# Reordered opening of a projection, and a merge stage that keeps its first rows on chip, in a one-core transformer block

## The chip, the cores and the metric

The kernel runs on one core of a Trainium2 chip. What counts is the device time of one execution in microseconds (us). Five engines work side by side, each on its own list of instructions in order, and they wait for one another on semaphores: TensorE (PE; PEld is its weight load), VectorE (DVE), ScalarE (ACT), GpSimd (POOL) and SyncE (SP). DMAs are issued from SP and, in the merge stage, from ACT. Times below are counted from the start of the span.

## The reference

For x of 4 x 1024 x 512, with `mod = silu(c) @ wmod` split into six vectors sa, ca, ga, sb, cb, gb for each batch element:

```
ga, gb = sign * max(|.|, 0.25)
h = layernorm(x) * (1 + ca) + sa
q, k, v = h Wq^T, h Wk^T, h Wv^T ;  rotary on q, k ;  16 heads of 32
x = x + ga * (softmax(causal(q k^T / sqrt(32))) v) Wo^T
h = layernorm(x) * (1 + cb) + sb
x = x + gb * ((silu(h Wg^T) * (h Wu^T)) Wd^T)          # 2048 inner columns
```

Everything is float32. Each float32 operand of a product is split into a high part that TensorE's fast format holds (`hi`, a copy on ACT) and the remainder (`lo`, a subtraction on DVE or POOL), and a product is three passes: hi*hi, hi*lo, lo*hi (`PASSES`, L43).

## The kernel before

The 4096 rows are eight tiles of 512 rows (t = 0 to 7; `i, u` with t = 2i + u in the projection), a tile is four subtiles of 128 rows (s), and the 512 columns are four blocks of 128 (k). Four stages follow each other, each a block of five engine programs: `project`, `attend`, `merge`, `mlp`. All engines meet at the end of a block. The order inside a block is written out by hand; there is no planner. Waits are semaphore counts.

**Projection** (`project`, L171). Of a tile: DVE takes statistics and normalises (`layernorm`, L333, with `rstds` on POOL, L432, in between), TensorE turns it (`turn`, L554), DVE scales and shifts it into `hf` (`modulated`, L347), ACT copies the high part and DVE subtracts the low part (`split`, L481 and L355). TensorE then runs four rotary pairs n = 0 to 3 (`rotary_pair`, L563: n = 0, 1 with the q weights, n = 2, 3 with the k weights, 24 matmuls each) and four value products (`value`, L577, 12 matmuls each). Of each pair DVE makes four products with cosine and sine (`rope`, L361), POOL adds them (`rotate`, L439), ACT copies the high part and POOL subtracts the low part (`r_split`, L488 and L447), SP stores both. There are two pair buffers and two product buffers, so pair n + 2 waits for rope n, and rope n + 2 for rotate n. In steady state (`tile`) the next tile is turned and split between the pairs of the current one. The opening is different: tile 0 is prepared whole, and the three weight matrices are copied on ACT (`weight_hi`, L517) and subtracted (`weight_lo`, L248) on POOL for q and k and on DVE for v. TensorE waits for all of tile 0's low parts before its first pair (L591). From there all eight tiles run `tile`, in a loop over i but for the last two.

**Merge** (`merge`, L1130). For tile t: TensorE multiplies by Wo (`project_out`, 48 matmuls), DVE multiplies by the gate (`gated`, L1219), POOL adds x (`residual`, L1264), DVE takes statistics (`stat`, `aggregate`), POOL forms scale and shift (`rstds`, L1270), ACT normalises (L1313), TensorE turns (L1188), ACT scales and shifts into `hf` (`modulated`, L1321), SP stores hf to memory. TensorE's order is project_out(t + 1), turn(t). ACT also copies and DVE subtracts the operand parts of a later tile (`ct_hi`, `ct_lo`). Into this the start of the next stage is woven: the rows of tiles 0 and 1 are loaded back from memory (`load_first_rows`, L1503), combined with each other on DVE (`combine`, L1525, four subtractions) and split in six steps, `rows_hi` on ACT (L1556) and `rows_lo` on POOL (L1567); the first two sets of weights are loaded, summed on DVE (`weight_sums`, L1456) and split in four groups each (`weight_hi`, L1479, `weight_lo`, L1495). The tables at L1254, L1282, L1283 and L1344 say after which tile or subtile each step runs. At the end TensorE runs six of the next stage's products with the last tile's work between them (L1200 to L1211).

**MLP** (`mlp`): a seven-product scheme for the gate and up products of two tiles at a time (`Feed`, `product`, L1575), then the down product.

Of the kernel before, what the change touches and what calls it, by code (L numbers as in the profile page):

```python
# [24 lines left out]
P = 128  # L25
# [145 lines left out]
def project(nc, top, x, wqkv, cT, wmod, cos, sin, ident_d, mask_d, q_d, k_d, v_d, gates, modc):  # L171
# [12 lines left out]
    with ExitStack() as ctx:  # L184
# [138 lines left out]
        def _(dve):  # L323
# [9 lines left out]
            def layernorm(i, u):  # L333
                t = i * 2 + u
                dve.wait_ge(x_in[u], (i + 1) * DMA)
                for s in range(SUB):
                    nc.vector.bn_stats(st[:, s], xt[u][:, s]).then_inc(stats, 1)
                dve.wait_ge(stats, (t + 1) * SUB)
                dve.sem_inc(stats_seen, 1)
                for s in range(SUB):  # L340
                    nc.vector.bn_aggr(mv[:, s], st[:, s]).then_inc(aggr, 1)
                dve.wait_ge(rstd_done, t + 1)
# [84 lines left out]
        def _(pool):  # L427
# [34 lines left out]
            for m in range(2):  # L462
                weight_lo(pool, nc.gpsimd, m)
# [10 lines left out]
        def _(act):  # L474
# [68 lines left out]
            with act.Fori(0, NT // 2 - 1) as i:  # L543
                for u in range(2):
                    tile(i, u, False)
# [5 lines left out]
        def _(pe):  # L551
# [52 lines left out]

            def last_tile(i, u):
# [47 lines left out]
            with pe.Fori(0, NT // 2 - 1) as i:  # L653
                for u in range(2):
                    tile(i, u)
# [473 lines left out]
def merge(nc, top, to_come, banks, feed, x, ctx_d, x1_d, h_d, modc):  # L1129
# [4 lines left out]
    with ExitStack() as ctx:  # L1134
# [32 lines left out]
        def _(sp):  # L1167
            for t in range(NT):
# [7 lines left out]
                sp.wait_ge(hf_done, (t + 1) * KT)  # L1176
                sp.dma_start(h_t[t], hf[u][:]).then_inc(h_stored[u], DMA)

        @block.tensor
        def _(pe):  # L1180
# [27 lines left out]
            turn(LAST)  # L1208
            pe.wait_ge(y_done, LAST * SUB + 4)
            feed.product(pe, 0, 1, 1, banks, True)  # L1210
            feed.product(pe, 0, 0, 4, banks, True)  # L1211

        @block.vector
        def _(dve):
# [25 lines left out]

            def following(t):
                for s in range(SUB):
# [9 lines left out]
            for t in range(LAST):  # L1252
                following(t + 1)
                for n in {3: (1, 3), 4: (2,), 5: (4,)}.get(t, ()):  # L1254
                    feed.combine(dve, 0, n, feed.first_raw, True)
                if t == 5:
                    feed.weight_sums(dve, 0, 0, sums_place[:, 0], True)
            feed.weight_sums(dve, 0, 1, sums_place[:, 1], True)

        @block.gpsimd  # L1260
        def _(pool):
# [20 lines left out]
            ROWS_AFTER = {(3, 0): (0,), (4, 0): (1,), (4, 1): (2,), (5, 0): (3,), (5, 1): (4,), (6, 1): (5,)}  # L1282
            GROUPS_AFTER = {(6, 0): (0, 1), (6, 1): (2, 3)}  # L1283
# [19 lines left out]
        def _(act):  # L1303
# [17 lines left out]
            def modulated(t):  # L1321
                if t >= 2:
                    act.wait_ge(h_stored[t % 2], t // 2 * DMA)
                for k in range(KT):
                    act.wait_ge(turn_done, t * KT + k + 1)
                    nc.scalar.activation(hf[t % 2][:, k], turned[:, k], ACT.Identity, bias=modc[:, 2, t // 2, k:k + 1],
                                         scale=modc[:, 3, t // 2, k:k + 1]).then_inc(hf_done, 1)

            ct_load(2)
            for t in range(LAST):  # L1330
# [41 lines left out]
class Feed:  # L1372
# [21 lines left out]
    def __init__(self, nc, ctx, h_d, w_guT, third, hidden):  # L1394
# [19 lines left out]
        self.rows_in, self.w_in = sem("rows_in"), [sem(f"w_in{n}") for n in range(2)]  # L1414
        self.summed, self.w_hi_done, self.w_lo_done = sem("summed"), sem("w_hi"), sem("w_lo")
# [87 lines left out]
    def load_first_rows(self, engine, u):  # L1503

        for k in range(2):
            engine.dma_start(self.first_raw[:, k, u], self.h_t[u, :, k]).then_inc(self.rows_in, DMA)

# [13 lines left out]
    def rows_loaded(self, engine, b, k, first):  # L1521

        engine.wait_ge(self.rows_in, 4 * DMA if first else (2 * b + k + 1) * 2 * DMA)
# [82 lines left out]
def mlp(nc, banks, feed, w_downT, gates, x1_d, out):  # L1606
# [4 lines left out]
    with ExitStack() as ctx:  # L1611
# [44 lines left out]
        def _(sp):  # L1656
# [14 lines left out]
            def pair(b, first, last):  # L1671
# [11 lines left out]
                if first:  # L1683
                    for n in range(2):
                        sp.wait_ge(feed.x1_stored[n], B * DMA)
                        sp.wait_ge(feed.h_stored[n], B * DMA)
# [62 lines left out]
        def _(act):  # L1749
# [8 lines left out]
            def snapshot(b, j, part, first):  # L1758
                if first and part == 0 and j == 1:
                    for stored_part in (feed.x1_stored[1], feed.h_stored[0]):  # L1760
                        act.wait_ge(stored_part, B * DMA)
# [215 lines left out]
```

## Time and profile before

| what | value |
|---|---|
| median of three runs | 2075.59 us (2074.71 to 2075.96) |
| the profiled execution, its own time | 2075.32 us |
| its span, first to last instruction | 2073.4 us |
| TensorE busy | 1997.0 us, 96% of the span |
| DVE, ACT, POOL busy | 59%, 46%, 51% |
| mean granted TensorE clock | 0.988 of full speed |

The span is 1.9 us shorter than the time of the same execution; a saving in the span is one in the time. TensorE's idle time is the span less its busy time, about 76 us, and the question for any change is which of these gaps it closes and which it opens.

### The profile page before, as it was taken

To read this page: it belongs to the slowest core of one execution; us is meant where nothing else is said; L and a number is where in the kernel's file an instruction comes from. 1 tells how busy PE (TensorE), PEld (TensorE's weight loads), DVE (VectorE), ACT (ScalarE), POOL (GpSimd) and SP (SyncE) were. 2 spreads that over 40 slices of the span, in tenths; PEclk is the share of its full clock that TensorE was granted. 3 is DMA by queue.
4 is the path that set the end of the run, shared out by engine and by line. 5 is a ranking of instruction groups with operands and counts; after the bars stand their busy time and mean duration, and the time that the engine had idled before them with its cause. 6 is when DMAs were issued, how large, how long until landed. Compare 5 with 4: busy or idle time off the path is not lost. (4 is left out here: it accounts for less than half of the span.)

```text
span 2073.4 us, 31691 instructions
## 1 busy us (share of the span) xinstructions
PE 1997.0 (96%) x10676; PEld 1464.3 (71%) x10676; DVE 1223.5 (59%) x1906; ACT 954.0 (46%) x1770; POOL 1055.1 (51%) x769
## 2 busy tenths in 40 slices
PE   5999998999999999999977999999999999999998
PEld 4888875555555555554865888888888888888886
DVE  6666665777776777773653455544555546445522
ACT  2222213555564655565554554345443554345522
POOL 4666553433543443445584546745476455654524
PEclk9999998999999999999999999999999999999999
DMA  7545549545446435312962212422123311422112
GB/s 286 193 172 193 172 164 247 119 103 131 96 95 133 103 83 116 100 52 71 327 232 101 67 51 77 132 67 67 62 87 99 96 51 56 137 77 71 41 46 107
DMA packets 168134, 242.79 MB, mean 117 GB/s; under 512 B 8720, under 2 KB 100144, under 8 KB 163888
## 3 DMA queue, kind: packets, MB, share of 16 engines
q1 hardware_dynamic: 161552, 231.37, 38.0%
q10 hardware_dynamic: 6432, 9.47, 1.3%
q8 instruction: 88, 1.44, 0.3%
q14 instruction: 62, 0.51, 0.1%
HBM read 164.77 MB, written 75.51 MB: 116 GB/s over the span
## 5 line engine op out<-in xcount | busy, mean ns | idle before, releaser
L1047 ACT ACTIVATE attend_probs<-attend_trans 128x512 f32<-128x512 f32 (+3 forms) x768 | 336.0, 492 | 260.6 <-PE attend_trans L890 257.8
L131 DVE TENSOR_REDUCE top_maxima<-attend_score 128x1 f32<-128x384 f32 (+3 forms) x330 | 196.8, 633 | 94.2 <-PE attend_score L122 94.1
L1089 POOL TENSOR_SCALAR_AFFINE_SELECT attend_probs<-attend_probs 128x512 f32<-128x512 f32 x128 | 81.5, 637 | 269.4 <-ACT attend_probs L1047 269.4
L131 DVE TENSOR_REDUCE top_first<-attend_score 128x1 f32<-128x512 f32 x240 | 155.3, 685 | 34.4 <-PE attend_score L116 33.9
L906 PE MATMUL attend_acc<-attend_probs,attend_vs 128*32 128x512 f32 (+3 forms) x1536 | 165.1, 502 | 1.1 <-POOL attend_probs L1089 0.7
L1499 POOL TENSOR_TENSOR feed_w1l<-mlp_sums,feed_w1h 128x768 fp32r<-128x768 f32 (+1 forms) x62 | 81.5, 1314 | 121.3 <-ACT feed_w1h L1493 121.3
L1499 POOL TENSOR_TENSOR feed_w0l<-mlp_sums,feed_w0h 128x768 fp32r<-128x768 f32 (+1 forms) x62 | 80.1, 1291 | 123.0 <-ACT feed_w0h L1493 123.0
L1594 PE MATMUL mlp_banks<-feed_rows_h,feed_w1h 128*128 128x512 f32 x448 | 138.2, 390 | 4.5 <-POOL feed_w1l L1499 2.8
L1594 PE MATMUL mlp_banks<-feed_rows_h,feed_w0h 128*128 128x512 f32 x448 | 138.8, 391 | 2.6 <-ACT mlp_hidden L1603 1.7
L1594 PE MATMUL mlp_banks<-feed_rows_h,feed_w0l 128*128 128x512 f32 x448 | 138.4, 390 | 0.0
L1594 PE MATMUL mlp_banks<-feed_rows_l,feed_w0h 128*128 128x512 f32 x448 | 138.4, 390 | 0.0
L1594 PE MATMUL mlp_banks<-feed_rows_h,feed_w1l 128*128 128x512 f32 x448 | 138.2, 390 | 0.0
L1594 PE MATMUL mlp_banks<-feed_rows_l,feed_w1h 128*128 128x512 f32 x448 | 137.9, 389 | 0.0
L1110 POOL TENSOR_TENSOR top_v_out<-attend_probs 128x2048 f32<-128x2048 f32 x16 | 73.5, 4594 | 94.9 <-ACT attend_probs L1047 94.9
L1829 DVE TENSOR_TENSOR mlp_third<-mlp_banks,mlp_third 128x512 f32<-128x512 f32 x64 | 44.2, 691 | 121.4 <-ACT mlp_third L1603 121.4
L1752 ACT ACTIVATE mlp_hidden<-mlp_hidden 128x512 f32<-128x512 f32 x64 | 40.4, 632 | 139.4 <-DVE mlp_hidden L1825 139.4
L1594 PEld LDWEIGHTS mlp_banks<-feed_rows_h,feed_w1h 128*128 128x128 f32 x448 | 83.9, 188 | 23.2 <-issue 4.2
L1727 PE MATMUL mlp_banks<-mlp_wd1h,mlp_hid1h 128*128 128x512 f32 x256 | 99.9, 390 | 0.0
L1727 PE MATMUL mlp_banks<-mlp_wd1h,mlp_hid1l 128*128 128x512 f32 x256 | 99.6, 389 | 0.0
L1727 PE MATMUL mlp_banks<-mlp_wd1l,mlp_hid1h 128*128 128x512 f32 x256 | 99.6, 389 | 0.0
L1727 PE MATMUL mlp_banks<-mlp_wd0h,mlp_hid0l 128*128 128x512 f32 x256 | 99.6, 389 | 0.0
L1727 PE MATMUL mlp_banks<-mlp_wd0h,mlp_hid0h 128*128 128x512 f32 x256 | 99.6, 389 | 0.0
(227 smaller groups left out, 4954.5 us busy)
## 6 DMA issues: line engine op xcount, KB each, us to landing
feed_raw<-w_guT SPq DMA_DIRECT2D x62, 512.0 KB, 4.5
mlp_wd_raw<-w_downT SPq DMA_DIRECT2D x64, 256.0 KB, 2.8
project_xt<-x SPq DMA_DIRECT2D x8, 1024.0 KB, 6.4
q_hi<-project_r_hi SPq DMA_DIRECT2D x16, 512.0 KB, 2.8
q_lo<-project_r_lo SPq DMA_DIRECT2D x16, 512.0 KB, 3.7
k_hi<-project_r_hi SPq DMA_DIRECT2D x16, 512.0 KB, 2.8
k_lo<-project_r_lo SPq DMA_DIRECT2D x16, 512.0 KB, 3.7
v<-top_v_out SPq DMA_DIRECT2D x32, 256.0 KB, 3.8
```

The source lines that it names most:

```text
L131: self.nc.vector.reduce_max(to, scored, AX.X).then_inc(self.unit_read, 1)
L906: last = nc.tensor.matmul(acc[i * DK:(i + 1) * DK, 0, off:], vs[g][:, j, i * DK:(i + 1) * DK], probs[s % BUFS][:, i, off:], start=j == 0, ...
L1047: nc.scalar.activation(probs[s % BUFS][:, i, off:], trans[:, (s * HG + i) % RING, off:], ACT.Exp, scale=SCALE).then_inc(exp_done, 1)
L1089: nc.gpsimd.affine_select(block_, block_, [[0, HG], [1, P]], ALU.is_ge, 0.0, base=0, channel_multiplier=-1).then_inc(masked, 1)
L1110: nc.gpsimd.tensor_tensor(total[:], so_far[:], probs[s % BUFS][:], ALU.add).then_inc(added, 1)
L1499: self.nc.gpsimd.tensor_tensor(lo, source, raw(hi), ALU.subtract).then_inc(self.w_lo_done, 1)
L1594: last = self.nc.tensor.matmul(banks[:, j % 2 * 3 + bank], self.w[j % 2][ws][:, w_at, k], self.rows[hs][:, rows_at, k], start=which in (1, ...
L1727: last = nc.tensor.matmul(banks[:, s], hid_s[j % 2][hs][:, s // SUB, s % SUB * P:(s % SUB + 1) * P], wd[j % 2][ws][:], start=j == 0 and on ...
L1752: nc.scalar.activation(hidden[:, j, 0], hidden[:, j, 0], ACT.Silu).then_inc(silu1_done, 1)
L1829: nc.vector.tensor_tensor(third[:, j % 2], banks[:, j % 2 * 3 + 2], third[:, j % 2], ALU.add).then_inc(up2, 1)
```

## The change

In the projection: `layernorm` on DVE is cut in two (`statistics`, `normalise`); the subtraction of the k weights moves from POOL to DVE; ACT splits tile 0 before it copies the k and v weights; TensorE's first tile gets an order of its own, `first_tile`, in which the first pass of pairs 0 and 1 goes through block by block as the high parts arrive and the passes with low parts follow; tile 1's preparation is woven into tile 0's pairs and values on all engines; tiles 0 and 1 are written out ahead of the loop on PE, DVE and ACT.

In the merge stage: ACT writes the scaled rows of tiles 0 and 1 straight into the place from which they are combined (`feed.first_raw`), one wait and one semaphore increment behind each of its eight instructions; their stores and the four loads go; the four `combine`, six row splits, the weight loads, sums and splits move to earlier places, from behind tile 2 to tile 7, the combines between subtiles; TensorE's last turn goes behind all six products; ACT's snapshots, the weight copies for set 1 and the last normalise are reordered.

```diff
@@ project, vector
+            weight_lo(dve, nc.vector, 1)
+            dve.wait_ge(const_in, 2 * DMA)
+            rope(0, 0, 0)
+            statistics(0, 1)
+            rope(0, 0, 1)
+            normalise(0, 1)
             weight_lo(dve, nc.vector, 2)
-            dve.wait_ge(const_in, 2 * DMA)
-            with dve.Fori(0, NT // 2 - 1) as i:
+            rope(0, 0, 2)
+            modulated(0, 1, (0, 1))
+            split(0, 1, (0, 1))
+            rope(0, 0, 3)
+            modulated(0, 1, (2, 3))
+            split(0, 1, (2, 3))
+            tile(0, 1)
+            with dve.Fori(1, NT // 2 - 1) as i:
@@ project, gpsimd
-            for m in range(2):
-                weight_lo(pool, nc.gpsimd, m)
+            weight_lo(pool, nc.gpsimd, 0)
@@ project, scalar
-            for m in range(2):
+            weight_hi(0)
+            split(0, 0, range(KT))
+            for m in range(1, 3):
                 weight_hi(m)
-            split(0, 0, range(KT))
-            weight_hi(2)
...
+            r_split(0, 0, 0)
+            split(0, 1, (0, 1))
+            v_copy(0, 0, 0)
+            r_split(0, 0, 1)
+            split(0, 1, (2, 3))
+            v_copy(0, 0, 1)
+            r_split(0, 0, 2)
+            v_copy(0, 0, 2)
+            r_split(0, 0, 3)
+            v_copy(0, 0, 3)
+            tile(0, 1, False)
@@ project, tensor
+            def first_tile():
+                pe.wait_ge(w_hi_done, 1)
+                for k in range(KT):
+                    pe.wait_ge(h_hi_done, k + 1)
+                    for n in range(2):
+                        for a in range(2):
+                            cols = (n * 2 + a) * P
+                            nc.tensor.matmul(pair[n][:, a], w[0][0][:, k, cols:cols + P], h[0][0][:, k],
+                                             start=(k == 0), stop=False)
+                pe.wait_ge(w_lo_done[0], 1)
+                for n in range(2):
+                    for ws, hs in ((1, 0), (0, 1)):
+                        for k in range(KT):
+                            if n == 0 and hs == 1:
+                                pe.wait_ge(h_lo_done, CR_HLO + k + 1)
+                            for a in range(2):
+                                cols = (n * 2 + a) * P
+                                last = nc.tensor.matmul(pair[n][:, a], w[0][ws][:, k, cols:cols + P], h[0][hs][:, k],
+                                                        start=False, stop=(hs == 1 and k == KT - 1))
+                    last.then_inc(pair_done, 1)
+                pe.wait_ge(w_lo_done[1], 1)
+                for n in range(2, 4):
+                    rotary_pair(0, 0, n)
+                turn(0, 1, (0, 1))
+                pe.wait_ge(w_lo_done[2], 1)
+                pe.wait_ge(mod_read, 2)
+                value(0, 0, 0)
+                turn(0, 1, (2, 3))
+                for s in range(1, SUB):
+                    value(0, 0, s)
@@ merge, sync
-                sp.wait_ge(hf_done, (t + 1) * KT)
-                sp.dma_start(h_t[t], hf[u][:]).then_inc(h_stored[u], DMA)
+                if t >= 2:
+                    sp.wait_ge(hf_done, (t + 1) * KT)
+                    sp.dma_start(h_t[t], hf[u][:]).then_inc(h_stored[u], DMA)
@@ merge, tensor: the end
-            turn(LAST)
             pe.wait_ge(y_done, LAST * SUB + 4)
             feed.product(pe, 0, 1, 1, banks, True)
             feed.product(pe, 0, 0, 4, banks, True)
+            turn(LAST)
@@ merge, vector
+            COMBINE_AFTER = {(4, 1): 1, (4, 2): 3, (5, 1): 2, (5, 2): 4}
             def following(t):
...
+                    if (t, s) in COMBINE_AFTER:
+                        feed.combine(dve, 0, COMBINE_AFTER[t, s], feed.first_raw, True)
+                    if t >= LAST - 1 and s == 1:
+                        dve.wait_ge(ct_lo_done, NT - 2)
+                        feed.weight_sums(dve, 0, t - LAST + 1, sums_place[:, t - LAST + 1], True)
...
-                for n in {3: (1, 3), 4: (2,), 5: (4,)}.get(t, ()):
-                    feed.combine(dve, 0, n, feed.first_raw, True)
@@ merge, gpsimd
-            ROWS_AFTER = {(3, 0): (0,), (4, 0): (1,), (4, 1): (2,), (5, 0): (3,), (5, 1): (4,), (6, 1): (5,)}
-            GROUPS_AFTER = {(6, 0): (0, 1), (6, 1): (2, 3)}
+            ROWS_AFTER = {(2, 3): (0,), (3, 0): (1,), (3, 2): (2,), (4, 0): (3,), (4, 2): (4,), (5, 0): (5,)}
+            GROUPS_AFTER = {(5, 2): (0,), (6, 0): (1,), (6, 1): (2, 3)}
@@ merge, scalar
-                if t >= 2:
-                    act.wait_ge(h_stored[t % 2], t // 2 * DMA)
+                if t >= 4:
+                    act.wait_ge(h_stored[t % 2], (t // 2 - 1) * DMA)
...
+                    to = feed.first_raw[:, k % 2, t, k // 2] if t < 2 else hf[t % 2][:, k]
...
+                    if t < 2:
+                        act.wait_ge(hf_done, t * KT + k + 1)
+                        act.sem_inc(feed.first_rows_done, 1)
...
-                    for u in range(2):
-                        act.wait_ge(h_stored[u], DMA)
-                        feed.load_first_rows(act, u)
                     feed.load_weights(act, 0, 0, True)
-                for step in {3: (0, 1), 4: (2, 3), 5: (4,), 6: (5,)}.get(t, ()):
+                if t == 5:
+                    feed.load_weights(act, 0, 1, True)
+                for step in {2: (0, 1), 3: (2, 3), 4: (4,), 5: (5,)}.get(t, ()):
                     feed.rows_hi(act, 0, step, feed.first_raw, True)
-                if t == 6:
-                    for group in range(4):
-                        feed.weight_hi(act, 0, 0, group, sums_place[:, 0], True)
-            feed.load_weights(act, 0, 1, True)
+                for group in {5: (0,), 6: (1, 2, 3)}.get(t, ()):
+                    feed.weight_hi(act, 0, 0, group, sums_place[:, 0], True)
+            nc.scalar.activation(warm[:], eps[:], ACT.Silu)
             modulated(LAST - 1)
-            nc.scalar.activation(warm[:], eps[:], ACT.Silu)
             act.wait_ge(x1_stored[0], B * DMA)
-            for part in range(2):
-                feed.snapshot(act, 0, 0, part, banks, True)
+            feed.snapshot(act, 0, 0, 0, banks, True)
+            feed.weight_hi(act, 0, 1, 0, sums_place[:, 1], True)
+            feed.snapshot(act, 0, 0, 1, banks, True)
             normalise(LAST)
             feed.snapshot(act, 0, 0, 2, banks, True)
+            for group in range(1, 4):
+                feed.weight_hi(act, 0, 1, group, sums_place[:, 1], True)
             modulated(LAST)
-            for group in range(4):
-                feed.weight_hi(act, 0, 1, group, sums_place[:, 1], True)
```

In `ROWS_AFTER` and `GROUPS_AFTER` a key (t, s) stands behind `residual(t + 1, s)`; in `COMBINE_AFTER` a key (t, s) stands inside tile t.

## Rows read from the trace of the kernel before

**Rows 1.** The page's first part: busy us of each engine, share, instructions.
```profile
PE 1997.0 (96%) x10676; PEld 1464.3 (71%) x10676; DVE 1223.5 (59%) x1906; ACT 954.0 (46%) x1770; POOL 1055.1 (51%) x769
```
**Rows 2.** TensorE's waits, longest: engine line waited for: total us, times, longest.
```profile
PE merge_turned L1194 <- ACT slots L1318: 16.9, 5, 7.9
...
PE pair L570 <- DVE project_h0l L359: 9.9, 1, 9.9
```
**Rows 3.** Busy time by engine, granted clock, DMA share, GB/s in one stretch.
```profile
29.00:30.00 1.00, 1.00 (x3) 0.81 (x4) 1.00 (x1) 0.00 (x0) 0.00 (x0) 0.50 1.05 387
```
**Rows 4.** Timeline of TensorE, opening: start, us, what xcount [idle before].
```profile
15.40 3.47 PE L560 MATMUL turned<-top_ident,project_xn 128*128 128x128 f32 x16
28.79 2.07 PE L570 MATMUL pair<-project_h0h,project_wqh 128*128 128x512 f32 x4 [9.92 <-DVE project_h0l L359]
...
64.77 1.07 PE L570 MATMUL pair<-project_h1h,project_wqh 128*128 128x512 f32 x4
...
75.65 1.04 PE L560 MATMUL turned<-top_ident,project_xn 128*128 128x128 f32 x8
```
**Rows 5.** Timeline of VectorE, opening.
```profile
20.59 8.07 DVE L359 TENSOR_TENSOR project_h0l<-project_hf,project_h0h 128x512 fp32r<-128x512 f32 x4 [0.68 <-ACT project_h0h L486]
...
30.79 2.46 DVE L337 BATCH_NORM_STATS2 project_st<-project_xt 128x6 f32<-128x512 f32 x4
...
35.19 1.92 DVE L344 TENSOR_SCALAR project_xn<-project_xt,project_mv,project_rstd 128x512 f32<-128x512 f32 x4 [1.42 <-POOL project_rstd L437]
37.02 0.68 DVE L366 TENSOR_TENSOR project_prod<-pair,project_cos_sb 128x512 f32<-128x512 f32 x1
```
**Rows 6.** Timeline of ScalarE, opening.
```profile
19.95 2.17 ACT L486 ACTIVATE project_h0h<-project_hf 128x512 fp32r<-128x512 f32 x4
```
**Rows 7.** Timeline of GpSimd, opening.
```profile
17.41 4.57 POOL L251 TENSOR_TENSOR project_wql<-slots,project_wqh 128x2048 fp32r<-128x2048 f32 x1 [5.91 <-ACT project_wqh L520]
21.91 5.00 POOL L251 TENSOR_TENSOR project_wkl<-slots,project_wkh 128x2048 fp32r<-128x2048 f32 x1
...
39.57 1.29 POOL L444 TENSOR_TENSOR project_r<-project_prod 128x512 f32<-128x512 f32 x1 [4.42 <-DVE project_prod L369]
...
43.39 2.41 POOL L450 TENSOR_TENSOR project_r_lo<-project_r,project_r_hi 128x1024 fp32r<-128x1024 f32 x1 [1.28 <-ACT project_r_hi L492]
```
**Rows 8.** Timeline of TensorE, merge and the start of the MLP.
```profile
1055.47 3.67 PE L1194 MATMUL merge_turned<-top_ident,slots 128*128 128x128 f32 x16 [7.88 <-ACT slots L1318]
...
1102.64 3.67 PE L1194 MATMUL merge_turned<-top_ident,slots 128*128 128x128 f32 x16 [6.56 <-ACT slots L1318]
...
1113.95 0.70 PE L1594 MATMUL mlp_banks<-feed_rows_h,feed_w1h 128*128 128x512 f32 x2 [0.32 <-PEq L1134]
```
**Rows 9.** Timeline of GpSimd, merge.
```profile
1024.07 0.20 POOL L1272 TENSOR_TENSOR merge_few<-merge_mv,merge_few 128x4 f32<-128x4 f32 x1 [1.33 <-DVE merge_mv L1235]
...
1031.08 1.29 POOL L1268 TENSOR_TENSOR slots<-slots,merge_y 128x512 f32<-128x512 f32 x1 [5.41 <-DMA slots<-x]
1037.32 4.63 POOL L1571 TENSOR_TENSOR feed_rows_l<-feed_first_rows,feed_rows_h 128x2048 fp32r<-128x2048 f32 x1 [4.95 <-ACT feed_rows_h L1565]
...
1047.22 1.09 POOL L1272 TENSOR_TENSOR merge_few<-merge_mv,merge_few 128x4 f32<-128x4 f32 x1 [1.33 <-DVE merge_mv L1235]
...
1050.49 1.90 POOL L1279 TENSOR_TENSOR merge_few<-merge_few 128x4 f32<-128x4 f32 x1
...
1097.51 0.29 POOL L1272 TENSOR_TENSOR merge_few<-merge_mv,merge_few 128x4 f32<-128x4 f32 x1 [1.33 <-DVE merge_mv L1235]
```
**Rows 10.** Timeline of VectorE, merge.
```profile
1047.06 2.48 DVE L1544 TENSOR_TENSOR feed_first_rows<-feed_first_rows 128x1024 f32<-128x1024 f32 x2
...
1050.06 2.27 DVE L1239 TENSOR_TENSOR ct_l<-top_v_out,ct_h 128x2048 fp32r<-128x2048 f32 x1
```
**Rows 11.** Timeline of ScalarE, merge.
```profile
1025.77 2.94 ACT L1318 ACTIVATE slots<-slots,merge_few 128x512 f32<-128x512 f32 x4
...
1103.85 3.28 ACT L1326 ACTIVATE merge_hf<-merge_turned,modc 128x512 f32<-128x512 f32 x4 [0.79 <-PE merge_turned L1194]
```

More of the change, by code:

```diff
@@ L333, in layernorm, with statistics @@
             def layernorm(i, u):
+                statistics(i, u)
+                normalise(i, u)
+            def statistics(i, u):
                 t = i * 2 + u
@@ L341, in layernorm, with normalise @@
                     nc.vector.bn_aggr(mv[:, s], st[:, s]).then_inc(aggr, 1)
+            def normalise(i, u):
+                t = i * 2 + u
                 dve.wait_ge(rstd_done, t + 1)
@@ L542, in _ @@
             nc.scalar.activation(top.ident_r[:], ident[:], ACT.Copy).then_inc(top.const_done, 1)
-            with act.Fori(0, NT // 2 - 1) as i:
+            r_split(0, 0, 0)
[9 more added lines that the diff above has]
+            tile(0, 1, False)
+            with act.Fori(1, NT // 2 - 1) as i:
                 for u in range(2):
@@ L652, in _ @@
             turn(0, 0, range(KT))
-            with pe.Fori(0, NT // 2 - 1) as i:
+            first_tile()
+            tile(0, 1)
+            with pe.Fori(1, NT // 2 - 1) as i:
                 for u in range(2):
@@ L1253, in _ @@
                 following(t + 1)
-                for n in {3: (1, 3), 4: (2,), 5: (4,)}.get(t, ()):
-                    feed.combine(dve, 0, n, feed.first_raw, True)
-                if t == 5:
-                    feed.weight_sums(dve, 0, 0, sums_place[:, 0], True)
-            feed.weight_sums(dve, 0, 1, sums_place[:, 1], True)
         @block.gpsimd
@@ L1321, in modulated @@
             def modulated(t):
-                if t >= 2:
-                    act.wait_ge(h_stored[t % 2], t // 2 * DMA)
+                if t >= 4:
+                    act.wait_ge(h_stored[t % 2], (t // 2 - 1) * DMA)
                 for k in range(KT):
                     act.wait_ge(turn_done, t * KT + k + 1)
-                    nc.scalar.activation(hf[t % 2][:, k], turned[:, k], ACT.Identity, bias=modc[:, 2, t // 2, k:k + 1],
-                                         scale=modc[:, 3, t // 2, k:k + 1]).then_inc(hf_done, 1)
+                    to = feed.first_raw[:, k % 2, t, k // 2] if t < 2 else hf[t % 2][:, k]
+                    last = nc.scalar.activation(to, turned[:, k], ACT.Identity, bias=modc[:, 2, t // 2, k:k + 1],
+                                                scale=modc[:, 3, t // 2, k:k + 1])
+                    last.then_inc(hf_done, 1)
+                    if t < 2:
+                        act.wait_ge(hf_done, t * KT + k + 1)
+                        act.sem_inc(feed.first_rows_done, 1)
             ct_load(2)
@@ L1414, in __init__ @@
         self.rows_in, self.w_in = sem("rows_in"), [sem(f"w_in{n}") for n in range(2)]
+        self.first_rows_done = sem("first_rows_done")
         self.summed, self.w_hi_done, self.w_lo_done = sem("summed"), sem("w_hi"), sem("w_lo")
@@ L1499, in weight_lo @@
         self.nc.gpsimd.tensor_tensor(lo, source, raw(hi), ALU.subtract).then_inc(self.w_lo_done, 1)
-    def load_first_rows(self, engine, u):
-        for k in range(2):
-            engine.dma_start(self.first_raw[:, k, u], self.h_t[u, :, k]).then_inc(self.rows_in, DMA)
     def load_rows(self, engine, b, k):
@@ L1521, in rows_loaded @@
     def rows_loaded(self, engine, b, k, first):
-        engine.wait_ge(self.rows_in, 4 * DMA if first else (2 * b + k + 1) * 2 * DMA)
+        if first:
+            engine.wait_ge(self.first_rows_done, 2 * KT)
+        else:
+            engine.wait_ge(self.rows_in, (2 * b + k - 1) * 2 * DMA)
     def combine(self, dve, b, n, source, first, k=0):
@@ L1685, in pair @@
                         sp.wait_ge(feed.x1_stored[n], B * DMA)
-                        sp.wait_ge(feed.h_stored[n], B * DMA)
+                        sp.wait_ge(feed.h_stored[n], (B - 1) * DMA)
                 if not last:
@@ L1759, in snapshot @@
                 if first and part == 0 and j == 1:
-                    for stored_part in (feed.x1_stored[1], feed.h_stored[0]):
-                        act.wait_ge(stored_part, B * DMA)
+                    act.wait_ge(feed.x1_stored[1], B * DMA)
+                    act.wait_ge(feed.h_stored[0], (B - 1) * DMA)
                 if part == 0 and not first:
```

## The prediction

> **What bounds the kernel now.** I read the busy times first: TensorE is busy 96% of the span, no other engine above 59% [rows 1]. So time can go only where TensorE idles, or where its clock is low. TensorE's own waits come next [rows 2]: 16.9 us in five waits of the merge stage's turn for ACT's normalise, and 9.9 us in one wait of the first pair for DVE's low parts. These are the two places that the change touches. [...] From 64.77 us on, TensorE runs the projection at 24 matmuls in 5.44 us (48 in 10.88) [rows 4]: 0.227 us each. Four matmuls are 0.91, a value product (12) 2.72, an MLP product (6) 1.36.
>
> The next question is what makes TensorE wait. In the opening it is a queue on POOL: the k weights' subtraction holds POOL from 21.91 to 26.91 [rows 7], and DVE's four low parts, which take 0.6 to 0.7 each alone (the same size as one rope step, 0.68), take 8.07 [rows 5]. A DVE subtraction of two SBUF operands does not run beside a POOL subtraction; it waits for its end. The merge stage shows the same from the other side: POOL's tiny instruction at 1047.22 takes 1.09 instead of 0.20 [rows 9] while DVE's combine runs, and the one at 1050.49 takes 1.90 while DVE's ct_lo runs to 1052.3 [rows 9, 10].
>
> **The opening.** Durations: POOL weight subtraction 4.57, POOL rotate 2 x 1.28, POOL low part 2.4 [rows 7]; DVE weight subtraction 2.3 (ct_lo has its size [rows 10]), rope 2.4, statistics 2.9 with the aggregates, normalise 1.9 [rows 5]; ACT's four high parts 2.17, 0.6 each [rows 6].
> ACT's high parts now follow DVE's scaled blocks at once; the last is done near 20.6 rather than 22.1. TensorE ends its turn at 18.9 [rows 4]. First pass of pairs 0 and 1: 16 matmuls, 18.9 to 22.5, with each block's high part there in time. The q low weights come at 22.0 [rows 7], no wait: 8 matmuls to 24.3. DVE's first low part is still held by POOL to 22.0 and ends at 22.5; the other three find POOL free and end by 24.4: 8 matmuls to 26.1, pair 0 is done. Pair 1 to 29.75. DVE's k weights: 24.4 to 26.7, in time. Rope 0 to 29.1, statistics to 32.0, rope 1 to 34.4, so pairs 2 (from 29.75) and 3 (from 35.2) find their buffers free; end 40.65. The 9.9 us wait and the slow clock behind it (1.4 us) are gone.
> Then comes a fork that no row decides: does DVE's normalise, with one tensor operand, wait for POOL's rotate as a two-operand subtraction does? If not, it ends at 36.3, v's low weights at 38.6, and turns and values run through: tile 1 starts at 53.2. If it does, it ends at 37.9, POOL's low part comes between, v's low weights end at 42.5, TensorE waits 1.05; rope 2 and the scaled blocks are late by as much, the second turn waits 1.3, the last value waits 0.6 for ACT's copy; tile 1 starts at 55.6. Against 64.77 that is 11.6 or 9.2.
> What is late next: POOL runs tile 0's four rotates and low parts, each rotate also waiting for ACT's copy (now behind value copies), to 61.1 or 63.9, then rstds (1.3); DVE's normalise and rope 0 of tile 1 stand behind it and end at 66.7 or 69.5. TensorE needs that rope for pair 2 of tile 1, which it reaches at 64.9 or 67.3: a new wait of 1.8 or 2.2. (Before, TensorE passed here at 76.4 without one.) Net 9.7 or 6.9 us; I take 8.3. From there on TensorE is saturated to the end of the projection, so the shift is kept. SP's queue: the load of tile 2 now stands behind the wait for v's low weights, about 42 instead of 31; it lands some 10 us later, before DVE asks at 55. The clock is no loss as long as TensorE stays busy; one slow stretch as at 28.79 would cost 1.4.
>
> [...]
>
> **The merge stage.** In steady state a tile costs TensorE 10.9 + 1.9, 12.7 us. From rstds of tile 3 (1024.07) to that of tile 7 (1097.51) the four tiles took 73.4 [rows 9], 18.4 each. Two losses in this are DMA waits: POOL waits 5.41 for x and 4.95 for the first row split, whose rows come back from memory. Four MB of traffic (two stores, four loads) go with the change, and with them, I take it, both waits. The six row splits (4.63 and five of 2.4 by size [rows 7, 9]), four residuals of 1.29, rstds of 1.65 (when nothing collides) stay.
> I followed POOL and DVE from 1022.7, tile 3's last residual, letting a two-operand DVE instruction and a POOL instruction take turns.
> Tile 3: row split 0 now runs here, to 1027.35. ct_lo(5) has waited for it and goes first, to 1029.6, so rstds starts there, 5.5 later than before; normalise (2.94 [rows 11]) ends at 1034.3, and turn 3 waits 1.2.
> Tile 3 to 4: rstds 1.65 + residuals 5.2 + two row splits 4.7 + two combines that block POOL, 2.4 (two in 2.48 [rows 10]) + 1.3 for DVE's last statistics = 15.2: rstds 4 at 1044.85 (before 1047.22).
> Tile 4 to 5: the same, and ct_lo in the middle of rstds, +1.6: 16.9, rstds 5 at 1061.75. Turn 4 at 1051.2, 4.3 before the old one (1055.47 [rows 8]).
> Tile 5 to 6: rstds with ct_lo 3.15, residuals 5.2, one row split 2.4, one weight group 1.3, 1.15 for statistics, and a wait of 3.1 that the change adds: row split 5 stands behind POOL's first residual, while ACT makes its copy only after normalise (2.94), a DMA issue and 1.0 for itself; the three other residuals are queued behind it. 16.3: rstds 6 at 1078.05.
> Tile 6 to 7: 1.65 + 5.2 + three weight groups 3.3 (by size) + 2.5 for ACT's copy behind normalise + 1.3 = 13.95: rstds 7 at 1092.0, 5.5 before the old 1097.51.
> The end: normalise 7 ends 1.75 + 2.94 later, 1096.7 (old: turn 7 at 1102.64). In between TensorE runs the six products, with waits for snapshots and for the weight group that POOL makes after rstds 7; then snapshot 0.6 and the last product 1.36, turn 7 at 1098.7. Behind the turn only ACT's modulated is left (3.3 from the turn's start [rows 11]), and 0.35 for the block's end: the MLP's first product at 1102.35. Before, the time from turn 7 to there was 11.3 (1102.64 to 1113.95 [rows 8]): modulated, four weight copies, their subtractions, two products at the low clock. Gain of the merge: 1113.95 - 1102.35 = 11.6, of which 5.5 by tile 7 and 6.1 behind it. [...]
> Bounds: if TensorE alone paced tiles 3 to 7, the MLP would start near 1086, gain 28; if each of the four tiles costs 1.6 more, as one more ct_lo collision, gain 5.
>
> **Sum.** 8.3 + 11.6 = 19.9. The profiled execution: 2075.32 - 19.9 = 2055.4; the median of the runs lies 0.3 above it: 2055.7.
>
> **Rivals.** [...]
> [...]
> (c) Slower: combine, in order in the middle of a tile, delays the gate products behind it; these delay residuals, statistics, rstds, and ACT's next row copy behind normalise, so that the waits add up in a ring POOL, ACT, DVE. Price: at 23.2 per tile, the worst old tile (1024.07 to 1047.22), rstds 7 falls at 1122.5, the MLP at 1132.9, 19 late; with the opening's 8.3 that is 2086. It decides from 21.6 a tile on. Against: 10.4 of the 23.2 were the two DMA waits.
> [...]
>
> **How the numbers follow.** Forecast (both gain, 2050 to 2062) 0.64, (a) 0.14, (b) 0.13, (c) 0.05, (d) 0.04. The opening's spread is 6.9 to 9.7, the merge's 5 to 17 with (a) and (b) in part: total gain 11 to 28, range 2047 to 2065, which leaves out the far ends of (a) and (b), (c) and (d). A change under 0.2%, 4 us, is about what cannot be told from none. Faster 0.91, same 0.04, slower 0.05.
>
> **What would show it.** Right: the first pair's 9.9 us wait gone, TensorE without a gap between 19 and 40, tile 1 at 53 to 56, a wait of about 2 us before its third pair; no DMA wait of POOL or of row splits in tiles 3 to 5; row split 5 on POOL waiting some 3 us for ACT; ct_lo and combines lengthened beside POOL; the MLP's first product 17 to 22 us earlier. Wrong: turns 4 and 5 without waits (b), rstds more than 17.5 apart (a, c), a low clock between 19 and 29.

## The result: 11.2 us faster, 8.7 less than forecast

The changed kernel takes 2064.03 us in the median (2057.52 to 2068.61, 8 runs) against 2075.24 before (2072.57 to 2076.64, 8 runs): ratio 0.9947 [0.9937, 0.9956]. The profiled execution took 2065.60, its span 2063.8. The time lies in the range, near its upper end; the sum of 19.9 did not arrive. The changed kernel's MLP starts 11.3 earlier, not 17 to 22.

Line numbers of after: pairs L599, L641 and L651 (the opening), attention's scores L952, turn L1257, rstds L1338, row splits L1639, weight splits L1569, MLP products L1662.

**Busy time and TensorE's waits, after** (the page's first part, then the waits; compare [rows 1, 2]):

```profile
PE 1998.5 (97%) x10676; PEld 1464.0 (71%) x10676; DVE 1230.0 (60%) x1907; ACT 954.1 (46%) x1770; POOL 1049.0 (51%) x768
...
PE attend_trans L952 <- issue: 8.2, 2, 4.6
PE merge_turned L1257 <- ACT slots L1384: 8.0, 5, 3.2
...
PE pair L599 <- DVE project_prod L376: 1.4, 1, 1.4
```

The first pair's 9.9 is gone and the turns wait 8.0 instead of 16.9. But a wait that the prediction does not have is now as large as those of the turns: 8.2 us in two waits of attention, with no releaser ("issue").

**The opening after**, on TensorE, VectorE and GpSimd:

```profile
18.70 3.90 PE L641 MATMUL pair<-project_h0h,project_wqh 128*128 128x512 f32 x16
22.44 1.98 PE L651 MATMUL pair<-project_h0h,project_wql 128*128 128x512 f32 x8
...
53.34 1.07 PE L599 MATMUL pair<-project_h1h,project_wqh 128*128 128x512 f32 x4
...
67.58 1.16 PE L599 MATMUL pair<-project_h1h,project_wkh 128*128 128x512 f32 x4 [1.39 <-DVE project_prod L376]
```
```profile
34.27 2.98 DVE L351 TENSOR_SCALAR project_xn<-project_xt,project_mv,project_rstd 128x512 f32<-128x512 f32 x4
37.17 2.28 DVE L251 TENSOR_TENSOR project_wvl<-slots,project_wvh 128x2048 fp32r<-128x2048 f32 x1
```
```profile
34.58 1.47 POOL L464 TENSOR_TENSOR project_r<-project_prod 128x512 f32<-128x512 f32 x1
...
37.22 4.48 POOL L469 TENSOR_TENSOR project_r_lo<-project_r,project_r_hi 128x1024 fp32r<-128x1024 f32 x1 [1.17 <-ACT project_r_hi L510]
```

Tile 1 starts at 53.34 instead of 64.77 [rows 4]. The pair for which TensorE waits 1.39 (and 0.71 at the turn ahead of it) ran at 76.44 before: 8.86 gained. DVE's normalise takes 2.98 instead of 1.92 [rows 5] beside POOL's rotate; behind it DVE's weight subtraction goes first, and POOL's low part takes 4.48 instead of 2.41 [rows 7].

**Where it went.** GpSimd's first add of a head group marks attention's pace: one per 39.2 us. Around the branch back of the loop over the two middle batches, first before, then after:

```profile
635.82 4.60 POOL L1110 TENSOR_TENSOR top_v_out<-attend_probs 128x2048 f32<-128x2048 f32 x1 [5.95 <-ACT attend_probs L1047]
...
680.69 4.60 POOL L1110 TENSOR_TENSOR top_v_out<-attend_probs 128x2048 f32<-128x2048 f32 x1 [5.96 <-ACT attend_probs L1047]
```
```profile
626.30 4.60 POOL L1172 TENSOR_TENSOR top_v_out<-attend_probs 128x2048 f32<-128x2048 f32 x1 [5.95 <-ACT attend_probs L1109]
...
682.68 4.59 POOL L1172 TENSOR_TENSOR top_v_out<-attend_probs 128x2048 f32<-128x2048 f32 x1 [7.61 <-ACT attend_probs L1109]
```

At 626.30 the kernel is still 9.5 us ahead. The branch costs 44.87 - 39.2 = 5.7 before and 56.38 - 39.2 = 17.2 after, 11.5 more. TensorE there, before and after (timeline), and after by stretches (span, busy us of PE, PEld, DVE, ACT, POOL, granted clock, DMA share, GB/s):

```profile
660.25 0.68 PE L890 MATMUL attend_trans<-top_q,top_k 98*128 98x384 f32 x1 [2.69 <-issue]
```
```profile
651.70 0.44 PE L952 MATMUL attend_trans<-top_q,top_k 98*128 98x384 f32 x1 [3.66 <-issue]
...
659.66 0.70 PE L952 MATMUL attend_trans<-top_q,top_k 98*128 98x384 f32 x2 [4.58 <-issue]
```
```profile
650.00:660.00 10.00, 3.72 (x16) 3.38 (x17) 2.08 (x3) 1.48 (x3) 0.00 (x0) 0.62 0.97 212
660.00:670.00 10.00, 10.00 (x41) 5.43 (x44) 5.06 (x10) 2.30 (x7) 1.27 (x2) 0.50 0.75 161
670.00:680.00 10.00, 10.00 (x54) 5.09 (x46) 5.45 (x9) 2.90 (x7) 1.87 (x2) 0.68 0.07 26
```

Before, one wait, at the first matmul behind the branch; after, a second one 14 matmuls later, and a granted clock of 0.50 behind both. The DMA engines are full just then (share 0.97): SyncE issues 3.5 MB of q, k and v from 648.24 on.

**The merge after**, on GpSimd and TensorE:

```profile
1029.45 2.25 POOL L1338 TENSOR_TENSOR merge_few<-merge_mv,merge_few 128x4 f32<-128x4 f32 x1
...
1046.08 0.20 POOL L1338 TENSOR_TENSOR merge_few<-merge_mv,merge_few 128x4 f32<-128x4 f32 x1 [1.33 <-DVE merge_mv L1298]
...
1062.11 0.20 POOL L1338 TENSOR_TENSOR merge_few<-merge_mv,merge_few 128x4 f32<-128x4 f32 x1 [1.33 <-DVE merge_mv L1298]
1068.91 2.38 POOL L1639 TENSOR_TENSOR feed_rows_l<-feed_first_rows,feed_rows_h 128x1024 fp32r<-128x1024 f32 x1 [2.81 <-ACT feed_rows_h L1633]
...
1077.62 0.20 POOL L1338 TENSOR_TENSOR merge_few<-merge_mv,merge_few 128x4 f32<-128x4 f32 x1 [1.33 <-DVE merge_mv L1298]
...
1091.65 0.20 POOL L1338 TENSOR_TENSOR merge_few<-merge_mv,merge_few 128x4 f32<-128x4 f32 x1 [1.65 <-DVE merge_mv L1298]
```
```profile
1052.26 3.38 PE L1257 MATMUL merge_turned<-top_ident,slots 128*128 128x128 f32 x16 [3.18 <-ACT slots L1384]
...
1102.66 0.90 PE L1662 MATMUL mlp_banks<-feed_rows_h,feed_w1h 128*128 128x512 f32 x2 [2.39 <-PEq L1196]
```

rstds 3 to 7 take 62.2 us instead of 73.4 [rows 9]; the DMA wait for row splits is gone. From the merge's first turn (995.11 before, 997.32 after) to the MLP product of [rows 8] it is 105.34 instead of 118.84, 13.5 gained; to the end of the span 1066.5 instead of 1078.3, 11.8 gained. So the span closes: 9.3 ahead when attention is in its stride, 11.5 lost at the branch, 11.8 won behind it: 9.6.

### The profile page after: what moved, and what is told of

The parts are those of the page before. It is cut to its first block and busy times, and to the rows that moved or that the text cites. A ratio compares the mean times of both kernels' runs of the same rounds, so it can differ in the third digit from the quotient of the medians.

```text
span 2063.8 us, 31635 instructions
## 1 busy us (share of the span) xinstructions
PE 1998.5 (97%) x10676; PEld 1464.0 (71%) x10676; DVE 1230.0 (60%) x1907; ACT 954.1 (46%) x1770; POOL 1049.0 (51%) x768
## 5 line engine op out<-in xcount | busy, mean ns | idle before, releaser
L1662 PE MATMUL mlp_banks<-feed_rows_h,feed_w1h 128*128 128x512 f32 x448 | 138.4, 390 | 5.0 <-PEq L1196 2.4
L1569 POOL TENSOR_TENSOR feed_w1l<-mlp_sums,feed_w1h 128x768 fp32r<-128x768 f32 (+1 forms) x62 | 81.7, 1318 | 120.7 <-ACT feed_w1h L1563 120.7
L1569 POOL TENSOR_TENSOR feed_w0l<-mlp_sums,feed_w0h 128x768 fp32r<-128x768 f32 (+1 forms) x62 | 80.1, 1291 | 123.3 <-ACT feed_w0h L1563 123.3
L1662 PE MATMUL mlp_banks<-feed_rows_h,feed_w0h 128*128 128x512 f32 x448 | 138.8, 391 | 2.6 <-ACT mlp_hidden L1671 1.4
L1662 PE MATMUL mlp_banks<-feed_rows_l,feed_w1h 128*128 128x512 f32 x448 | 138.4, 390 | 0.0
L1662 PE MATMUL mlp_banks<-feed_rows_h,feed_w1l 128*128 128x512 f32 x448 | 138.3, 390 | 0.0
L1662 PE MATMUL mlp_banks<-feed_rows_l,feed_w0h 128*128 128x512 f32 x448 | 138.3, 390 | 0.0
L1662 PE MATMUL mlp_banks<-feed_rows_h,feed_w0l 128*128 128x512 f32 x448 | 137.8, 389 | 0.0
L469 POOL TENSOR_TENSOR project_r_lo<-project_r,project_r_hi 128x1024 fp32r<-128x1024 f32 x32 | 78.9, 2465 | 44.4 <-ACT project_r_hi L510 44.4
L1662 PEld LDWEIGHTS mlp_banks<-feed_rows_h,feed_w1h 128*128 128x128 f32 x448 | 83.8, 188 | 23.2 <-issue 4.8
```

The source lines that it names most:

```text
L469: nc.gpsimd.tensor_tensor(r_lo[n % 2][:], r[n % 2][:], raw(r_hi[n % 2][:]), ALU.subtract).then_inc(r_lo_done, 1)
L1569: self.nc.gpsimd.tensor_tensor(lo, source, raw(hi), ALU.subtract).then_inc(self.w_lo_done, 1)
L1662: last = self.nc.tensor.matmul(banks[:, j % 2 * 3 + bank], self.w[j % 2][ws][:, w_at, k], self.rows[hs][:, rows_at, k], start=which in (1, ...
```

## Experiments

The experiments form three groups (e1 to e4, e5 to e8, e9 to e12); "before" is the median of the kernel before in the same group. A wait without a releaser is one in which TensorE waits for no other engine and no data that the profile shows; the theories say what decides it.
**e1, e2, e3: each half alone, and the change again.** e1 has the new project function and the old rest, e2 the reverse, e3 is the changed kernel.

> Only the projection's opening is changed; the merge stage is that of before. The opening itself gains 8.9 us in the changed kernel's trace (third pair of tile 1 at 67.58 instead of 76.44). [...]
> Only the merge stage is changed; the opening is that of before. From the first turn of the merge (995.1 before, 997.3 after) to the MLP's first product the changed kernel's trace shows 105.3 us instead of 118.8: a gain of 13.5. Theory A (the new opening causes the loss at attention's branch): idle there 2.7 us as before, time 2075.2 - 13.5 = 2061.7, that is faster than with both changes. Theory B (chance): 2061.7 with a spread up to 2072. Theory C (the merge change causes it): about 2073.

> The changed kernel once more, for a second profile. Theory A (code length or place): the same two waits of 3.7 and 4.6 us at attention's branch, time 2063 to 2066. Theory B (chance of each execution): other waits there, and the time follows them: the runs so far lie between 2057.5 and 2068.6, where those of before lie between 2072.6 and 2076.6; a run at 2058 should show some 6 us less lost between 626 and 683.

Before 2073.45 (13 runs). e1: 2071.85, ratio 0.9994 [0.9984, 1.0003]. e2: 2062.46, 0.9945 [0.9929, 0.9962]. e3: 2063.22, 0.994 [0.9923, 0.9956]. The traces of e1 and e3 have two waits at the branch, 8.0 in sum, the second at the same matmul as in after; e2 has one, of 2.6. The second wait comes with the new opening in all three traces: C falls, and so does B as its cause. Its price does vary: the adds at the branch stand 49.8 apart in e1 and 50.0 in e3, not 56.4, and so e1's time lies between A's 2077 and C's 2066.

**e4: the loop written out.**

```
-            with engine.Fori(1, B - 1) as b:
+            for b in range(1, B - 1):
```

> The changed kernel with attention's loop over batch elements 1 and 2 written out on all engines, so that nothing branches back there. Same work. Theory A and B (the loss is the loading of instructions behind the branch): the 8.2 us of waits without a releaser and the low clock behind them go; two groups of attention stand 39.2 us apart there as elsewhere (instead of 56.4), time about 2064 - 17 = 2047, and the spread of the runs shrinks below 4 us. Rival D (the loss is contention of the loads that SP issues at that point, and would hit straight code too): the gap stays and the time is 2060 to 2066.

2050.71 (2049.28 to 2053.03), 0.9884 [0.9868, 0.9901]. The same loads in the same place (the same columns as above, e4):

```profile
650.00:660.00 10.00, 10.00 (x71) 6.14 (x70) 8.66 (x16) 4.24 (x14) 2.46 (x4) 1.00 1.00 219
660.00:670.00 10.00, 10.00 (x73) 5.52 (x72) 7.61 (x13) 6.79 (x14) 3.97 (x2) 1.00 0.89 204
```

With DMA share 1.00 TensorE loses nothing in straight code, and the adds stand 39.3 apart. The load alone (D) is not the cause; the branch is needed. The gain over e3 is 12.5, not the 17 expected, as the branch costs 10.8 in e3 and 17.2 only in after's trace.

**e5, e6: TensorE's code moved.** Waits that are already met, counted as two to an instruction, at the head of TensorE's program; 120 in after, 276 in before. The pages count 60 instructions more in e5 (31695, after 31635) and 138 more in e6 (31829, before 31691).

```
             pe.sem_inc(v_done, CR_TILE * SUB)
+            for _ in range(120):
+                pe.wait_ge(v_done, 1)
```

> The changed kernel with 120 waits that are already met at the head of TensorE's program (60 instructions, since two waits share one), where TensorE waits for its first weights until 9.98 us anyway; nothing else differs. [...]
Before 2073.86. e5: 2059.17 (2056.74 to 2062.69), 0.9925 [0.9909, 0.9942]. e6: 2084.87 (2083.22 to 2088.87), 1.0055 [1.0038, 1.0071]. TensorE's waits without releaser in attention, e5 (all there is), then e6:

```profile
651.00 0.44 PE L954 MATMUL attend_trans<-top_q,top_k 98*128 98x384 f32 x1 [2.46 <-issue]
```
```profile
665.38 0.44 PE L892 MATMUL attend_trans<-top_q,top_k 98*128 98x384 f32 x1 [2.88 <-issue]
...
673.85 0.70 PE L892 MATMUL attend_trans<-top_q,top_k 98*128 98x384 f32 x2 [5.69 <-issue]
```

**e7: no load at the branch.** The last head group's q, k, v loads go out one group later.

```
-                if not last:
+                if not last and g < NG - 1:
...
                 store(b, g, 0)
+                if not first and g == 0:
+                    stage(b, NG - 1)
```

> [...]
2066.35 (2064.99 to 2069.64), 0.9964 [0.995, 0.9978]: slower than e3. At the branch, e7's timeline and its stretch:

```profile
655.61 0.69 PE L954 MATMUL attend_trans<-top_q,top_k 98*128 98x384 f32 x1 [3.34 <-issue]
```
```profile
650.00:660.00 10.00, 6.66 (x47) 5.23 (x44) 2.47 (x4) 4.04 (x9) 1.88 (x3) 0.77 0.11 34
```

With the DMA share at 0.11 the second wait is gone, though the code stands where it did; the first is as long as ever. So the second wait needs both, the place and the load. The adds stand 45.7 apart, worse than expected, and the time was lost elsewhere: two sets of loads in one group hold up the next group's own, TensorE waits 2.79 and 2.21 for them, and the adds there stand 43.6 and 43.0 apart, 8.0 lost in all:

```profile
568.76 0.73 PE L954 MATMUL attend_trans<-third_q,third_k 98*128 98x512 f32 x2 [2.79 <-DMA third_q<-top_lo]
...
735.98 0.73 PE L954 MATMUL attend_trans<-third_q,third_k 98*128 98x512 f32 x2 [2.21 <-DMA third_q<-top_lo]
```

**The instruction packets.** The profile counts an instruction queue by itself (packets, MB, share), 16 KB to a packet, before and after; TensorE has 22949 records in the trace of before, 261 to a packet, and 22937 in that of after, 252 (252 to 267 over all runs):

```profile
q8 instruction: 88, 1.44, 0.3%
```
```profile
q8 instruction: 91, 1.49, 0.3%
```

While TensorE runs the MLP of after without a gap, from 1354.9 to 1411.9 us, the packets of this queue start 126 and 125 matmuls apart. At the branch of after one starts at 647.76, just ahead of the first wait (648.04 to 651.70); the next starts at 656.91, inside the second wait (655.08 to 659.66), and takes 1.40. In e1, e3 and e6, too, a packet starts inside the second wait, 4.5 to 5.5 behind the end of the first. In e5 it comes as late, 5.2 behind the first wait, but TensorE runs on; in e7, without the load, it starts 0.6 behind the first wait. So the place decides whether TensorE needs the next block at once, and the load how late that block comes. That the queue is TensorE's is read from this agreement; the profile does not name its engine.

**e8, e9, e10: before, after and the opening alone, with e4's edit.**

> The kernel before with the attention loop over the middle batches written out on all engines. If the branch costs the kernel before what its spacing shows (44.87 against 39.2), the median falls by 5 to 6, to 2067.5 to 2068.5, and the changed kernel written out (2050.7) stands 17 to 18 below it, so that nearly all of the opening's 8.9 and the merge's 11 come through. If writing out gains by something else than the branch, it falls by as much as in the changed kernel, 12.5, to 2061.

> The changed kernel with the attention loop written out, once more, as the measure for the three that follow: 2049 to 2052, as e4.

> The new opening alone, with the attention loop written out. Theory A: without the branch nothing takes the opening's gain back, so this stands 8 to 9 below the kernel before written out (2069.97), at 2061 to 2062, and 11 to 12 above e9. Rival, that attention itself gives the opening back (its first group waits for rows that come no earlier): 2068 to 2070, and e9 owes its time to the merge alone.

e8: 2069.97 (10 runs), 0.9982 [0.9973, 0.9992], 3.9 below its before, less than the 5 to 6 of the spacing. Beside a before of 2074.59 (7 runs): e9 2052.0 (2051.11 to 2054.2), 0.9896 [0.9879, 0.9912]; e10 2060.26 (2059.07 to 2060.65), 0.993 [0.9914, 0.9947]. Counted from its own before, the opening gives 14.3 - 3.9 = 10.4, the merge 2060.26 - 2052.0 = 8.3 (11 to 12 expected), both 18.7: without the branch the forecast's 19.9 is nearly there. Attention gives nothing back: GpSimd's first add stands 6.6 earlier in e10 than in e8 (348.63, 355.23), its last 7.0 (902.33, 909.31). By these traces the opening is worth less than the 10.4 of the medians.

**e11, e12: the row splits in other gaps**, in e9.

```
-            ROWS_AFTER = {(2, 3): (0,), (3, 0): (1,), (3, 2): (2,), (4, 0): (3,), (4, 2): (4,), (5, 0): (5,)}
+            ROWS_AFTER = {(3, 0): (0, 1), (4, 0): (2, 3), (5, 0): (4, 5)}
...
+            ROWS_AFTER = {(2, 3): (0,), (3, 0): (1,), (3, 3): (2,), (4, 0): (3,), (4, 3): (4,), (5, 1): (5,)}
```

> As e9, with GpSimd's six row splits in three pairs, behind the first residual add of tiles 4, 5 and 6, and not one by one over tiles 3 to 6. If the amount of work that GpSimd has in a tile is what makes the turns late, two splits in tiles 4 and 5 as before and two instead of one in tile 6, the time rises by one split, 2.4 to 3.4, less the 2.8 that GpSimd waits there for ScalarE now: 2050 to 2052. If each split must find its own gap, the two in a row hold up the residual adds and the turns by 2.4 to 3.4 per tile in three tiles, 2058 to 2061.

> As e9, with the row splits 2 and 4 moved from the third residual add of tiles 4 and 5 to behind the fourth, where GpSimd waits 1.3 to 1.7 for VectorE's statistics, and split 5 one residual add later, where its input from ScalarE is there (2.8 of waiting). If the chain residual add, statistics, rstds, normalise sets the turns (3.2 of waiting at the turn of tile 4), the rstds of tiles 4 and 5 come 1.3 to 1.7 earlier each and that of tile 6 up to 2.6: 2046.5 to 2049. If a split behind the fourth add stands in front of the rstds just as much (2.4 to 3.4 of work against 1.3 to 1.7 of waiting), no change: 2050 to 2052.

e11 (the first): 2052.5 (2051.17 to 2055.41), 0.9893 [0.9876, 0.9909], as e9. That fits the amount of GpSimd's work in a tile as what counts, and not its spreading, but is not shown: e11's one trace, of its slowest run, takes 109.27 from the merge's first turn to the MLP's first product and e9's 105.73. e12 (the second): 2048.71 (2047.81 to 2049.82), 0.9877 [0.986, 0.9893], 3.3 below e9 and the fastest version. The size is as expected, the way to it only in part: rstds 4, 5 and 6 come 16.05, 16.02 and 15.18 behind the one ahead instead of 16.63, 16.41 and 15.50, so 0.6, 0.4 and 0.3 sooner, not 1.3 to 1.7 and 2.6. The second turn that waited 3.18 still stands 16.0 behind the one ahead, but waits 0.45 (first e9, then e12):

```profile
1036.10 1.97 PE L1257 MATMUL merge_turned<-top_ident,slots 128*128 128x128 f32 x16 [3.18 <-ACT slots L1384]
...
1052.17 3.47 PE L1257 MATMUL merge_turned<-top_ident,slots 128*128 128x128 f32 x16 [3.18 <-ACT slots L1384]
```
```profile
1036.79 3.68 PE L1257 MATMUL merge_turned<-top_ident,slots 128*128 128x128 f32 x16 [3.18 <-ACT slots L1384]
...
1052.79 1.97 PE L1257 MATMUL merge_turned<-top_ident,slots 128*128 128x128 f32 x16 [0.45 <-ACT slots L1384]
```

In e12 the first of these turns runs slowly (3.68), in e9 the second (3.47): the same delay, spent as slow work or as waiting. From the merge's first turn to the MLP's first product e12 takes 104.41, e9 105.73: the moves show 1.3 there. The rest comes later, where an MLP product waits 0.7 instead of 2.1 for GpSimd's weight split; that this is owed to the moves is not shown, as the same wait is 0.8 in after and e2 and 2.1 or 2.2 in e3, e4, e5 and e7, all without them. What belongs to which of the three moves was not taken apart.

## Why the prediction missed by 8.7

- **The opening, 8.3 forecast:** right. No gap on TensorE behind its turn, tile 1 at 53.34 (53.2 or 55.6), the new wait in front of the third pair 1.39 (about 2), 8.86 gained. The slow clock of [rows 3] is gone with the first wait: before, the first pair took 6.9 instead of 5.4; after, the clock is 1.00 from 18 to 60 us. At the fork the one-operand instruction is held up beside GpSimd's rotate (2.98, and 1.92 for tile 2 at 63.12, where GpSimd idles). But the second branch did not follow whole: VectorE's v weights went ahead of GpSimd's low part and were done at 39.45, near the first branch's 38.6, so TensorE did not wait. That 8.3, the middle of the two branches, came so close is in part luck: the fork fell to the second branch and tile 1's start to the first.
- **The merge, 11.6 forecast:** right in the main, and nearly in size: 13.5 to the named product, 11.8 to the end, 8.3 in the medians of e9 and e10 (e2: 11.0). Over the traces, the way from the merge's first turn to the end takes 1076.1 to 1078.8 with the old merge (five) and 1065.6 to 1068.8 with the new one (seven, e11 and e12 left out), some 10 less. The steps between rstds were forecast as 15.25, 16.9, 16.3, 13.95 and came as 16.63, 16.03, 15.51, 14.03, in sum 62.2 against 62.4: the first is 1.4 longer, and the next two make up for it by 0.9 and 0.8. Row split 5 waited 2.81 for ACT (3.1). Tile 3 came out better: rstds 3 stands 32.1 behind the first turn, forecast 34.5.
- **The step that failed is the sum.** "From there on TensorE is saturated to the end of the projection, so the shift is kept" holds to the projection's end and on to 626 us, but nothing in the prediction asks what attention does between there and the merge.
- **The chances for (a) and (b)**, and the merge's 5 to 17 in the range, stand for a merge that gains less or more than 11.6. No run shows a gain of 5 or of 17; the runs showed 13.5 to the named product, 11.8 to the end and 8.3 to 11.0 in the medians, with rstds at most 16.63 apart in after, not 17.5. That the time is as late as with a small gain in the merge has another cause, the branch.
- **Open:** why the changed kernel's runs spread over 11 us and the written-out one's over 4. In the profiled run of after the clock stays low into the stretch from 670 to 680 (0.68), in e3 it is 1.00 there and the branch costs 10.8; what decides that was not tried.

## What to carry over

A gain early in a kernel must be followed through every loop branch to the end: here straight code in front of a loop moved the loop's entry by 650 instructions against the blocks in which they arrive, and the branch back cost 11.5 us more where the new code had saved 8.86. Look in the trace for waits without a releaser just behind a branch, and where the loop has two passes only, write it out (12.5 us here, 3.9 in the kernel before) or move the code by some met waits (4 us). When spreading work over an engine's gaps, put it where that engine waits for another anyway: three moved row splits gave 3.3 us in the medians, of which 1.3 is traced to the merge.

## What was not expected of the hardware

A second wait of 4.6 to 5.7 us stood 14 matmuls behind the first one at the branch (after, e1, e3, e6); it was there only with the edge in that place and 206 to 212 GB/s of DMA traffic. Neither alone brought it: with the edge moved away at 224 GB/s one wait of 2.46 remained (e5), with the edge there at 34 GB/s one of 3.34 (e7). The granted clock fell to 0.50 behind such waits, so that 8.2 us of waiting cost 17.2 in after; in e3, where the clock was back at 1.00 sooner, 8.0 cost 10.8. And 138 instructions of nothing but met waits at the head of TensorE's program delayed its first matmul by 6.1 us (16.06 against 9.92).
